# A second key block joins the row maximum through ScalarE's relu in 20 of 128 rows of queries, with a new issue order

### What does this kernel compute?

```
xn  = layernorm(x)                                   # x: 4 x 2048 x 256
q, k, v = xn@Wq+bq, xn@Wk+bk, xn@Wv+bv               # 16 heads of 16 channels
e   = q@k.T + bias_table[clip(i-j+2047, 0, 498)]     # per head, 2048 x 2048
att = softmax(e / (sqrt(256)*clip(temp,0.1,10))) @ v
out = x + att@Wp+bp + binarized_ffn(xn)              # 256 -> 1024 -> gelu -> 256
```

### What does the change do?

For heads 4 to 13, in one tile of 128 queries out of four in each chunk (tile 2), that is in 20 of the kernel's 128 rows of 128 queries, the four reductions of a row become two. The keys 1,024 tokens apart are paired: max(a, b) = a + relu(b - a). GpSimd makes the difference of the two key blocks once per group of eight heads (`rise_keys`), the sync engine's DMAs lay it out per head (`load_rise`), TensorE multiplies queries by it into a ring entry (`rise`), ScalarE takes the relu of the two blocks at once into SBUF (`take_rise`), and VectorE adds it to the first block while it reduces. The two matmuls and two plain reductions of the second pair of blocks are dropped. `ORDER` is written anew as a whole: it holds 40 fewer `m`, and 20 `D` (rise), 20 `N` (key differences) and 10 `V` (loads) more. The order of the steps of the preparation differs too. The weights' high and low parts now lie in one tensor, whose room the key differences use later.

```diff
--- before.py
+++ after.py
@@ -45,6 +45,10 @@
 MROWS = SROWS + 2
 SLOTS = 3
 HIGH_AT = {"q": 0, "k": 1}
+
+RISE_HEADS = range(4, 14)
+RISE_TILES = ((0, 2), (1, 2))
+RISE_J = sorted({n // (HEADS // KT) for n in RISE_HEADS})
 
 TAB = 768
 NEAR = 384
@@ -89,42 +93,37 @@
 
 
 ORDER = """
-uMB08r12GWntonn734MnzttpwtijrWijpnetKnnweMnEr5ttZWtGieein%jj6fnEfFnetntptMqFtieijEjerWnetnnqwtntEtfifFjij
-mmsmeeqmmEefFFeEqmmUfvqFvmmmvmvvqQmmsmvvmgmvk
-mmvvTmmvmmvm#vmmmvvmmvmgmXm&mA
-mXmlmkm%lmmllTmmXmPmmXlmmlXmmPmX
...
+MBr08Wnn1otnnt2G7tMt3irWi4jnMpnUnttnrwjpt5zteiWwZjinnenGEee6jnpEMttffFttreiwWiKnnjejEFeefnuQtttnEtFq
+iifjqjmmmveeFmqmEfeqm%meEfvmmmFFvvsvmqmqmvmvvgmmmvvmsmkvvm#mmvv&mmvvTmmgm%llmmmllmmAmmXmlmklmmmllmmm
+XRTAmXmXmPmm#X%mXkPmmAXmmXmmXPTmXmAmXmmcXPXmmamlldlmmlmmNXmPXmmmXP&mNmXXmPkmXmmXPmmaXmHmm#HmmNPNTmdk
+XmhmhhXmPmXmXmhmPTXmXmN%mPmmaNkXHmmHm&mNXmPmhmXmPTmXSmXmmXPXhdmm#NmXPmmaXNXmhkPmXmmXNmVXmmXPXm%mmXPX
...
 """
+def unit_of(u):
+
+    if u < UNITS:
+        return 0, u // (2 * TPC), u % TPC, u // TPC % 2
+    return u // UNITS, u % UNITS // (2 * TPC), u % (2 * TPC) // 2, u % 2
+
+
+
+RISES = [(QCHUNKS * n + c, s) for n in RISE_HEADS for c, s in RISE_TILES]
+COVERED = {UNITS * h + 2 * TPC + 2 * s + half for h, s in RISES for half in range(2)}
+
 ITEMS = {
-    "m": [("max", u) for u in range(UNITS * ROUNDS)],
+    "m": [("max", u) for u in range(UNITS * ROUNDS) if u not in COVERED],
+    "D": [("rise", i) for i in range(len(RISES))],
+    "N": [("rise_keys", j, half, step) for j in RISE_J for half in range(2) for step in range(5)],
+    "V": [("rise_load", n) for n in RISE_HEADS],
     "X": [("exp", (t, t + 1)) for t in range(0, TILES * ROUNDS, PAIR)],
     "P": [("pv", h, quad) for h in range(ROUNDS) for quad in range(QUADS)],
     "S": [("sum", (h, h + 1)) for h in range(0, ROUNDS - 2, 2)] + [("sum", (ROUNDS - 2,))],
@@ -182,14 +181,7 @@
     "J": [("project", c, j, k) for c in (1, 0) for j in range(2) for k in range(KT)],
 }
 LAST_PART = {"l": 1, "y": 1}
-IN_SLOT, IN_RING = "mTSO", "XlAHy"
-
-
-def unit_of(u):
-
-    if u < UNITS:
-        return 0, u // (2 * TPC), u % TPC, u // TPC % 2
-    return u // UNITS, u % UNITS // (2 * TPC), u % (2 * TPC) // 2, u % 2
+IN_SLOT, IN_RING = "mTSO", "XlAHyD"
 
 
 def schedule():
@@ -201,8 +193,8 @@
         if letter in IN_RING:
             args = [ring] + args
             if letter == "X":
-                args.append(1 - unit_of(count["m"] - 1)[3] if count["m"] else 0)
-            if letter in "XA" or args[-1] == LAST_PART.get(letter) or letter == "H" and args[-1] % 2 == 1:
+                args.append(1 - unit_of(ITEMS["m"][count["m"] - 1][1])[3] if count["m"] else 0)
+            if letter in "XAD" or args[-1] == LAST_PART.get(letter) or letter == "H" and args[-1] % 2 == 1:
                 ring += 1
         elif letter in IN_SLOT or letter == "J" and args[-1] == 0:
             args = [maxima] + args
@@ -221,6 +213,8 @@
 ALPHA_DONE = [a[0] + 1 for k, a in STEPS if k == "alpha"][-1]
 MAX_DONE = {a[1]: a[0] + 1 for k, a in STEPS if k == "max"}
 HID_DONE = {(a[1], a[2]): a[0] + 1 for k, a in STEPS if k == "hidden"}
+LAST_MAX = [MAX_DONE[max(u for u in MAX_DONE if u // UNITS == h)] for h in range(ROUNDS)]
+RISE_DONE = [a[0] + 1 for k, a in STEPS if k == "rise"]
 SUM_DONE = {h: a[0] + 1 for k, a in STEPS if k == "sum" for h in a[1]}
 SUMS = [a[0] + 1 for k, a in STEPS if k == "sum"]
 Y_DONE = {a[1]: a[0] + 1 for k, a in STEPS if k == "y"}
@@ -300,8 +294,8 @@
         x_in = sb("x_in", [P, QT, EMB])
         xt_high = sb("xt_high", [P, CHUNKS, KT, CHUNK], F16)
         xt_low = sb("xt_low", [P, CHUNKS, KT, CHUNK], F16)
-        w_high = sb("w_high", [P, 3, KT, EMB], F16)
-        w_low = sb("w_low", [P, 3, KT, EMB], F16)
+        w_parts = sb("w_parts", [P, 2, 3, KT, EMB], F16)
+        w_high, w_low = w_parts[:, 0], w_parts[:, 1]
         wproj = sb("wproj", [P, KT, EMB])
         early = sb("early", [P, 3 * KT * EMB + 2 * TPC * EMB])
         w_qkv = early[:, 0:3 * KT * EMB].rearrange("p (a k c) -> p a k c", a=3, k=KT)
@@ -335,6 +329,12 @@
         w_raw = hid_parts[:].rearrange("p a m c -> p (a m c)").bitcast(F32)
         w1_raw = w_raw[:, 0:KT * HIDDEN].rearrange("p (k h) -> p k h", k=KT)
         w2_raw = w_raw[:, KT * HIDDEN:].rearrange("p (m c) -> p m c", m=HT)
+        w_room = w_parts[:].rearrange("p x a k c -> p (x a k c)")
+        rise_part = w_room[:, 0:4 * CHUNK].rearrange("p (o a c) -> p o a c", o=2, a=2)
+        rise_stack = w_room[:, 4 * CHUNK:6 * CHUNK].rearrange("p (s c) -> p s c", s=2)
+        rises = [xt[:, QCHUNKS:].rearrange("p c k t -> p (c k t)").bitcast(F32).rearrange("p (o c) -> p o c", o=2)
+                 for xt in (xt_high, xt_low)]
+        rise_val = qk_val
         hid = early[:, 2 * CHUNK:6 * CHUNK].rearrange("p (m c) -> p m c", m=HT // 2)
         y_val = qk_val[:].rearrange("p s (t c) -> p (s t) c", c=EMB)
         base = x_in[:, 0:OT, :]
@@ -379,6 +379,8 @@
         ring_ready, ring_taken = sem("ring_ready"), sem("ring_taken")
         pv_done, att_copied, att_split = sem("pv_done"), sem("att_copied"), sem("att_split")
         rden_ok = sem("rden_ok")
+        rise_split = sem("rise_split")
+        rise_loaded = [sem(f"rise_loaded{s}") for s in range(2)]
 
         signs_ok, sums_ok, scales_ok, sign2_ok = sem("signs_ok"), sem("sums_ok"), sem("scales_ok"), sem("sign2_ok")
         hid_ok, y_taken, base_ok = sem("hid_ok"), sem("y_taken"), sem("base_ok")
@@ -454,6 +456,17 @@
                                               (k_part, k_stack[:, slot, :], slice(half * OWN, (half + 1) * OWN))):
                         load_rows(dst, HALF * half, part[ch:ch + HDIM, j, :, tokens],
                                   HIGH_AT["q" if part is q_part else "k"], stack_loaded[slot])
+
+            def load_rise(n):
+
+                sp.wait_ge(rise_split, 2 * (RISE_J.index(n // (HEADS // KT)) + 1))
+                i = RISE_HEADS.index(n)
+                if i >= 2:
+                    sp.wait_ge(ring_taken, RISE_DONE[len(RISE_TILES) * (i - 1) - 1])
+                ch = HDIM * (n % (HEADS // KT))
+                for half in range(2):
+                    load_rows(rise_stack[:, i % 2, :], HALF * (1 - half), rise_part[ch:ch + HDIM, half, :, :],
+                              HIGH_AT["k"], rise_loaded[i % 2])
 
             def load_bias(n):
 
@@ -527,6 +540,8 @@
                     load_all_rows()
                 elif kind == "stack":
                     load_stack(*args)
+                elif kind == "rise_load":
+                    load_rise(*args)
                 elif kind == "bias":
                     load_bias(*args)
                 elif kind == "bias16":
@@ -674,6 +689,22 @@
                                 last = pe.matmul(ps[:, bank + half, 0:width], flip16[rows, at:at + P],
                                                  bias_exp[rows, part, HALF * low + 2 * P - width:HALF * low + 2 * P],
                                                  start=False, stop=part == low == 1)
+                last.then_inc(ring_ready, 1)
+
+            def rise(place, i):
+
+                bank = ring_slot(place)
+                h, s = RISES[i]
+                n, c = head_round(h)
+                at = RISE_HEADS.index(n)
+                if i % len(RISE_TILES) == 0:
+                    pe.wait_ge(rise_loaded[at % 2], 16 * 4 * (at // 2 + 1))
+                    pe.wait_ge(stack_loaded[n % SLOTS], 16 * STACK_LOADS * ((n - 1) // SLOTS + 1))
+                queries = slice((TPC * c + s) * P, (TPC * c + s + 1) * P)
+                for half in range(2):
+                    rows = slice(HALF * (1 - half), HALF * (1 - half) + SROWS)
+                    last = pe.matmul(ps[:, bank + half, :], q_stack[rows, n % SLOTS, queries],
+                                     rise_stack[rows, at % 2, :], start=True, stop=True)
                 last.then_inc(ring_ready, 1)
 
             def times_v(h, quad):
@@ -806,6 +837,8 @@
                     max_unit(*args)
                 elif kind == "exp":
                     scores(*args)
+                elif kind == "rise":
+                    rise(*args)
                 elif kind == "pv":
                     times_v(*args)
                 elif kind == "sum":
@@ -896,6 +929,15 @@
                 act.activation(exps[:, at:at + len(tiles), :], ps[:, bank:bank + len(tiles), :], ACT.Exp,
                                scale=scale_of_exps).then_inc(ring_taken, 1)
 
+            def take_rise(place, i):
+
+                act.wait_ge(ring_ready, place + 1)
+                if i >= 2:
+                    h, s = RISES[i - 2]
+                    act.wait_ge(unit_done, MAX_DONE[UNITS * h + 2 * s + 1])
+                bank = RING_BANKS[place % 2]
+                act.activation(rises[i % 2], ps[:, bank:bank + 2, :], ACT.Relu).then_inc(ring_taken, 1)
+
             def take_att(h):
 
                 act.wait_ge(pv_done, QUADS * (h + 1))
@@ -945,6 +987,7 @@
                 act.wait_ge(ring_ready, place + 1)
```

(60 more changed lines are left out.)

### What does the profiler show before the change?

The page is one execution under the profiler, slowest core; times in us unless marked ns, Lnnn a source line. Parts: engine busy times, 40 slices in busy tenths (PEclk is TensorE's granted clock), DMA queues, the critical chain, the costliest instruction groups (busy, mean ns, idle before and its releaser), DMA issues.

```text
span 416.8 us, 8806 instructions; the slowest of 8 cores (413.9 to 416.8 us)
## 1 busy us (share of the span) xinstructions
PE 402.9 (97%) x3159; PEld 152.9 (37%) x3159; DVE 371.4 (89%) x783; ACT 336.5 (81%) x390; POOL 198.9 (48%) x278
## 2 busy tenths in 40 slices
PE   8799989999999999999999999999999999999996
PEld 8674532333332323332243332332323232532353
DVE  5868878999999999999999999999999999898634
ACT  1786646888989999999877888999998978788870
POOL 8854503133776656544220259665355362274220
PEclk9899988999999999999999999999999999999999
DMA  7723162623022402231313050225223231400002
GB/s 191 201 79 113 24 110 35 119 54 91 0 40 83 100 18 40 79 102 36 85 40 80 1 115 7 55 65 81 40 53 82 41 80 20 101 2 18 0 2 101
DMA packets 22517, 26.91 MB, mean 65 GB/s; under 512 B 5270, under 2 KB 15194, under 8 KB 22474
## 3 DMA queue, kind: packets, MB, share of 16 engines
q1 hardware_dynamic: 22474, 26.35, 27.3%
HBM read 18.72 MB, written 1.20 MB: 48 GB/s over the span
## 4 chain that ended last, share of the span: by engine, by line
PE 84%; DVE 7%; ACT 2%; POOL 2%; issue 2%; DMA 2%; SPq 1%; ACTq 0%; POOLq 0%; DVEq 0%
PE ps L690 28%; PE ps L643 20%; PE ps L664 13%; PE ps L592 4%; DVE peaks L1107 4%; PE ps L674 2%; PE ps L759 2%; PE ps L620 2%; PE ps L779 2%; PE ps L760 2%; PE ps L743 2%; PE ps L702 1%; PE ps L584 1%; PE ps L744 1%; DMA k_stack<-k_part 1%
## 5 line engine op out<-in xcount | busy, mean ns | idle before, releaser
L1107 DVE TENSOR_REDUCE peaks<-ps 128x1 f32<-128x512 f32 x448 | 282.6, 683 | 14.2 <-PE ps L643 11.3
L896 ACT ACTIVATE exps<-ps 128x1024 f32<-128x1024 f32 x256 | 249.8, 1023 | 23.3 <-PE ps L664 16.6
L643 PE MATMUL ps<-k_stack,q_stack 48*128 48x512 f16 x512 | 137.8, 385 | 1.7 <-DMA k_stack<-k_part 0.6
L690 PE MATMUL ps<-exps,v_ones 128*32 128x512 f32 x1024 | 135.8, 604 | 0.0
L664 PE MATMUL ps<-q_stack,k_stack 50*128 50x512 f16 x512 | 112.6, 382 | 2.0 <-ACT exps L896 1.4
L643 PEld LDWEIGHTS ps<-k_stack,q_stack 48*128 48x128 f16 x512 | 37.1, 93 | 115.8 <-DVE peaks L1107 84.4
L1362 POOL TENSOR_SCALAR peak_rest<-peak 128x4 f32<-128x4 f32 x32 | 7.1, 221 | 120.5 <-DVE peak L1112 90.4
L1104 DVE CUSTOM_DVE_ANT_0 ps<-ps,bias_max 128x512 f32<-128x512 f32 x64 | 42.8, 715 | 1.0 <-PE ps L643 0.9
L664 PEld LDWEIGHTS ps<-q_stack,k_stack 50*128 50x128 f16 x512 | 26.1, 94 | 38.1 <-ACT exps L896 26.1
L690 PEld LDWEIGHTS ps<-exps,v_ones 128*32 128x32 f32 x1024 | 20.4, 108 | 40.8 <-issue 36.6
L1248 POOL TENSOR_TENSOR early<-early,zero_col 128x512 f16<-128x512 f32 x16 | 16.6, 1040 | 21.3 <-DVE x_in L1132 14.9
(11 more groups left out here) (170 smaller groups left out, 449.6 us busy)
## 6 DMA issues: line engine op xcount, KB each, us to landing
bias_max<-bias_dram SPq DMA_DIRECT2D x16, 640.0 KB, 4.8
bias_exp<-bias_dram SPq DMA_DIRECT2D x32, 80.0 KB, 2.9
x_in<-in_x SPq DMA_DIRECT2D x4, 512.0 KB, 7.9
q_stack<-q_part SPq DMA_DIRECT2D x30, 64.0 KB, 2.4
k_stack<-k_part SPq DMA_DIRECT2D x30, 64.0 KB, 2.3
k_stack<-k_part SPq DMA_DIRECT2D x34, 32.0 KB, 2.0
q_stack<-q_part SPq DMA_DIRECT2D x34, 32.0 KB, 2.0
hid_parts<-in_w1t SPq DMA_DIRECT2D x1, 1024.0 KB, 12.2
```

The source lines that it names most:

```text
L643: pe.matmul(ps[:, max_slot(place), :], q_stack[rows, n % SLOTS, queries], k_stack[rows, n % SLOTS, pair * CHUNK:(pair + 1) * CHUNK], start ...
L690: last = pe.matmul(ps[g * VCOLS:(g + 1) * VCOLS, ATT_BANK, :], v_ones[:, key_tile, n, :], exps[:, tile % RING, :], start=quad == 0, stop=q ...
L896: act.activation(exps[:, at:at + len(tiles), :], ps[:, bank:bank + len(tiles), :], ACT.Exp, scale=scale_of_exps).then_inc(ring_taken, 1)
L1107: dve.tensor_reduce(into, src, AX.X, ALU.max).then_inc(unit_done, 1)
```

### What were the times without the change?

| | before |
|---|---|
| time, median of 3 runs | 417.73 us (417.57 to 417.77) |
| the profiled execution | 418.57 us |
| its span, slowest core | 416.8 us (cores 413.9 to 416.8) |
| TensorE matmul busy | 402.9 us, 97% |
| VectorE busy | 371.4 us, 89% |
| ScalarE busy | 336.5 us, 81% |
| GpSimd busy | 198.9 us, 48% |
| granted TensorE clock | 0.988 to 0.991 |

### Did it help?

The edit hardly moved the run time (-0.24%).

| | before | after |
|---|---|---|
| time, median of 15 runs each | 417.73 us | 416.47 us |
| ratio, 95% interval | | 0.9976 (0.9968 to 0.9985) |
| VectorE busy in 80 to 360 us | 272.0 us | 256.5 us |
| ScalarE busy in 80 to 360 us | 250.0 us | 267.1 us |

What follows compares the result with a forecast made beforehand. VectorE was taken to bound the middle, then ScalarE: 19.6 us leave VectorE, 19.7 us join ScalarE, whose 269.7 us at 97% to 99% filling save 2 to 8 us. About 4 us off 417.7 gave 414.0 us, range 408.5 to 419.0.

Steps and rivals of the forecast that it cites:

- VectorE sets the pace: Middle of the kernel: VectorE, busy for 272.0 of 280 us against ScalarE's 250.0, was taken as the limit before the change.
- The forecast's 19.6 us off VectorE: In 20 changed rows, two plain reductions go and two become adding ones, 0.98 us less VectorE work per row.
- largely matmuls overlapping and not a full array: Middle stretch: TensorE's 278.5 busy us discounted, as its weight loads waited 69.8 us for VectorE, 20.8 for the exponentials.
- ScalarE as the new limit: Middle stretch after the change: VectorE has about 252 us of work and ScalarE 269.7, so ScalarE limits.
- The sum: Middle stretch: 20 more ring entries at 0.98 us add 19.7 us to ScalarE's 250.0, giving 269.7 us.
- The forecast of 4 us: Middle stretch: ScalarE filled to 97% gives 278 us, to 99% 272; about 4 us off was taken.
- The operation costs: In 20 changed rows: 19.6 us off VectorE, 19.7 us onto ScalarE, no more TensorE work, twenty GpSimd operations of about 1.1 us.
- The strongest way to the other side: Middle stretch: two ring places starve ScalarE or TensorE, ScalarE at most 96% busy, kernel about 420 us; slower given 0.25.

### Why was the prediction wrong?

The forecast was 414.0 us, about 4 us less, with 408.5 to 419.0 as the range; measured were 416.47 us, inside the range and in the right direction, but a quarter of the gain. The direction came out right because relief of VectorE was worth something; the reason given for it, that VectorE sets the pace, was wrong.

**The main cause.** In the middle of the kernel TensorE's stream of matmuls set the pace more than any other engine, before the change as after it, and the change takes nothing off TensorE: two matmuls of the maximum go, two of the rise (queries by the difference of two key blocks) come. Shown by the same small cuts made in both kernels. With the matmuls with V 448 columns wide instead of 512, some 12.4 us less work, the kernel before fell by 7.0 us (ratio 0.9832) and the changed one by 5.1 us. With VectorE's plain reductions cut by 17.9 us in all, nothing given to another engine, the kernel before fell by only 3.0 us (ratio 0.9927); with them cut by 15.1 us the changed one fell by 0.9 us. One us off TensorE was worth 0.57 us before, one off VectorE 0.17 us. The forecast's 19.6 us off VectorE are worth about 3.3 us at that price, an estimate (2.5 to 4.2 by the run's interval); 1.0 us was measured. The other 2.3 us went to the rest of the change, its relus, its further ring entries and its new order, and only a part of that is found (below).

**The step that failed: "VectorE sets the pace".** It was read from two numbers. The first was VectorE's 272.0 busy us in 280, 97%. An engine that is fed by another can be that busy when both are nearly full: with only the matmuls with V made narrower it was busy for 273.9 of 280 us, in a kernel 7 us faster. The second was that TensorE's weight loads waited 69.8 us for VectorE and 20.8 us for ScalarE. But here the loads ran ahead of the matmuls, and waited while the matmuls before them were still under way. The page before has both lines of the maximum, busy and mean first, idle time before them last:

```profile
L643 PE MATMUL ps<-k_stack,q_stack 48*128 48x512 f16 x512 | 137.8, 385 | 1.7 <-DMA k_stack<-k_part 0.6
...
L643 PEld LDWEIGHTS ps<-k_stack,q_stack 48*128 48x128 f16 x512 | 37.1, 93 | 115.8 <-DVE peaks L1107 84.4
```

115.8 us of idle time ahead of the loads, and 1.7 us ahead of the matmuls. After the change, the loads' wait for VectorE went down by 25 us and that for ScalarE up by 28 us, and the time moved by 1 us.

**The dismissal of TensorE's 278.5 busy us as "largely matmuls overlapping and not a full array".** The argument was half sound. The Trainium skill's page Perfetto Trace Analysis, section Identifying the Most-Contended Engine, says that matmul busy share is no good measure of how near TensorE is to its roofline. This trace agrees in that TensorE's busy time hardly told the kernels apart: 278.5 of 280 us before, and 277.8 with the narrower matmuls and 7.0 us less time. Its matmuls of the maximum also use 48 rows where others use 128. But a queue that is always occupied can be the limit without a full array, and the cut of TensorE's work shows that this came nearest to the limit. The chain that ended last had pointed there ahead of any run: 84% TensorE over the span before, 7% VectorE. The pieces are 0.99 us for a group of eight matmuls with V, 0.22 to 0.32 us for two of the scores and about 0.22 to 0.32 us for one or two of the maximum, one behind the other:

```profile
171.32 0.99 PE ps L690 x8
172.31 0.32 PE ps L643 x2
172.64 0.43 PE ps L664 x4
173.07 0.21 PE ps L643
173.28 0.99 PE ps L690 x8
```

**ScalarE as the new limit.** The sum gave ScalarE 269.7 us of work in the stretch; 267.1 were measured, and in 120 to 160 us it was busy for 39.4 of 40 us. Yet with 18 of the 20 relus cut to 8 columns, 13 us less work, the kernel took 416.13 us, about 0.7 us less by the ratios, and ScalarE's exponentials waited 14.4 us for the matmuls of the scores instead of 4.3. So the length of the relus was not what ate the gain. The forecast of 4 us came from asking how densely ScalarE could be filled, without asking what it waits for. That was TensorE already before the change: of 17.1 us of idle time before its exponentials in the stretch, 12.1 were waiting for the matmuls of the scores.

**The operation costs.** These held. Two plain reductions for two adding ones in 20 rows were to take 19.6 us off VectorE; its busy time fell by 20.4 us over the whole span (371.4 to 351.0) and by 15.5 us in 80 to 360 us. The relus were to add 19.7 us to ScalarE; 16.5 us came over the whole span and 17.1 in the stretch. GpSimd was busy for 21.6 us more in the stretch with the 20 key operations, and ScalarE waited for it 1.0 us.

**The strongest way to the other side** was that TensorE and ScalarE can't both be kept fed with two ring places. It put ScalarE at 96% busy or less and the kernel at about 420 us. ScalarE was at 95% (267.1 of 280 us), and the kernel still got a little faster. That the two engines wait more on each other has a sign in the chain, where ScalarE's exponentials rose from 1.0% to 9.6% of the middle; what this costs was not measured by itself.

**What stays open.** Of the 3.3 us or so that VectorE's relief was worth, 1.0 us arrived. From the first to the last of ScalarE's 31 copies of attention output it is the same: the change took 1.4 us off 313.3, and the kernel before with its reductions cut 2.9. The relus' length accounts for about 0.7 us; with relus and reductions both cut the changed kernel took 414.9 us, about what the kernel before took with its reductions cut (414.5 us). The rest could be the 20 further entries in the two ring places, each of which one engine has to fill and the other to empty, or the order of work, since order moves this kernel far more: with the rises undone and their maxima put back in lumps the new order took 437.8 us, and the rises placed into the old order took 458.4 us. Neither run isolates the order's share, and the change's own order with the maxima placed evenly was not tried. So the runs show why 20 us off VectorE could bring only some 3 us; most of the way from there to 1.0 us stays unexplained.

### What carries over to other kernels?

When two or three engines are all near or over 90% busy, as here, busy shares need not rank them, and neither need the waits of weight loads, which ran ahead. Look at the chain of waits and at the idle time before the matmuls themselves, and, if it can be measured, cut each engine's work by the same few per cent and take the price of a microsecond from that. The prices need not add up to one: here they were 0.57 for TensorE and 0.17 for VectorE before the change, and 0.41, 0.06 and 0.05 for TensorE, VectorE and ScalarE after it. Work moved between two engines that both wait for a third brings only a fraction of what was moved: here some 20 us off VectorE bought 1.0 us.

### What did the runs show that was not expected?

The price of a bad order. With the rises undone and 40 maxima put back beside their neighbours the kernel took 437.75 us, and TensorE, VectorE and ScalarE were all less busy than in the kernel before, which does the same work: 268.8, 260.1 and 233.7 of 280 us where it had 278.5, 272.0 and 250.0. With three banks for the maxima and two places in the ring, this placing cost 20 us, twenty times what the change itself gives.

A group of eight matmuls with V took 0.99 us in the chain with 512 columns and 0.89 us with 448: a tenth less for an eighth of the columns, so the cut took 12.4 us of work off TensorE and not the 15 expected.
